# Layer two of an edge block run two turns behind layer one in the source pass of a graph network

**Trace summary.** How to read it: one execution, slowest core, us unless ns; L and a number is a source line. 1 busy time by engine, 2 the same in 40 slices (tenths; PEclk the granted TensorE clock), 3 DMA queues, 4 the chain that set the end, 5 groups by cost and what they waited for, 6 DMA issues and landing times. The chain is left out here.

```text
span 1321.9 us, 20704 instructions
## 1 busy us (share of the span) xinstructions
PE 1007.2 (76%) x5924; PEld 779.5 (59%) x5924; DVE 998.6 (76%) x2441; ACT 307.8 (23%) x781; POOL 839.3 (63%) x824
## 2 busy tenths in 40 slices
PE   0131037999999999999999826788789888877888
PEld 0010024777777777676676615667667677666767
DVE  8888988888788888787788635766767667677674
ACT  0451042233223322232232111111111111111110
POOL 3000056777777777777777077777777777777750
PEclk9995556999999999999999956878988888898889
DMA  1000023788878888888788675888889989898876
GB/s 48 0 0 0 0 57 84 174 215 221 224 196 220 216 212 206 217 217 210 200 209 200 199 133 117 189 192 190 194 188 203 205 184 200 189 198 191 192 155 149
DMA packets 492904, 217.97 MB, mean 165 GB/s; under 512 B 424120, under 2 KB 455836, under 8 KB 492786
## 3 DMA queue, kind: packets, MB, share of 16 engines
q1 hardware_dynamic: 357442, 134.88, 42.8%
q10 hardware_dynamic: 110256, 62.42, 18.0%
q0 software_dynamic: 25088, 19.32, 8.5%
HBM read 136.97 MB, written 79.45 MB: 164 GB/s over the span
## 5 line engine op out<-in xcount | busy, mean ns | idle before, releaser
L576 POOL DMA_INDIRECT xa<-in_edge_attr_dram,gi x392 | 422.6, 1078 | 239.3 <-ACT gi L734 114.1
L595 POOL DMA_INDIRECT xa<-node_table,gi x392 | 400.8, 1022 | 150.2 <-issue 112.2
L1198 DVE BATCH_NORM_STATS2 stat<-xa 128x6 f32<-128x64 f32 x392 | 59.0, 213 | 168.6 <-DMA xa<-node_table,gi 168.5
L719 ACT ACTIVATE hid<-p_z,bias_z 128x512 f32<-128x512 f32 x98 | 113.1, 1154 | 202.2 <-issue 190.2
L1432 PE MATMUL p_g<-ident,hn 128*128 128x128 f32 x196 | 47.4, 330 | 119.4 <-DVE hn L1211 119.1
L767 ACT ACTIVATE sd<-mv,eps_t 128x4 f32<-128x4 f32 x98 | 29.2, 298 | 445.4 <-DVE mv L1203 436.1
L1127 DVE TENSOR_TENSOR_SCAN feats<-c_rows,feats,p_g 64x512 f32<-64x512 f32 x97 | 122.9, 1267 | 5.6 <-PE p_g L1378 2.1
L1140 DVE SCALAR_TENSOR_TENSOR shared<-win,node_of 112x1024 f32<-112x1024 f32 x98 | 117.1, 1195 | 12.5 <-PE p_z L1403 5.4
L1140 DVE SCALAR_TENSOR_TENSOR oneh<-win,node_of 112x1024 f32<-112x1024 f32 x98 | 120.4, 1228 | 6.1 <-DMA win<-records 6.1
L1129 DVE TENSOR_TENSOR_SCAN feats<-c_rows,feats,p_g 32x512 f32<-32x512 f32 x97 | 123.3, 1271 | 1.4
L1408 PE MATMUL p_u<-one 128*128 128x512 f32 x230 | 114.2, 582 | 0.0
(11 more groups left out here) (270 smaller groups left out, 1567.0 us busy)
## 6 DMA issues: line engine op xcount, KB each, us to landing
win<-records SPq DMA_DIRECT2D x980, 28.9 KB
records<-rec ACTq DMA_DIRECT2D x196, 132.0 KB
node_table<-dout SPq DMA_DIRECT2D x49, 512.0 KB, 3.5
din<-in_x_dram SPq DMA_DIRECT2D x48, 512.0 KB
din<-node_table SPq DMA_DIRECT2D x43, 512.0 KB, 4.7
out_dram<-dout SPq DMA_DIRECT2D x43, 512.0 KB
c_rows<-rows_src ACTq DMA_DIRECT2D x141, 128.0 KB
win<-records ACTq DMA_DIRECT2D x588, 28.9 KB
```

Source lines behind the costliest of these rows:

```text
L576: g.indirect_dma_start(out=xa[n % XRING][:, t, 0:FE], out_offset=None, in_=edge_attr, in_offset=bass.IndirectOffsetOnAxis(ap=gi[0][:, BT * ...
L595: g.indirect_dma_start(out=xa[k % XRING][:, t, :], out_offset=None, in_=T, in_offset=bass.IndirectOffsetOnAxis(ap=gi[1][:, BT * n + t:BT * ...
L719: s.activation(hid[n % 2][:, :].rearrange("p (t n) -> p n t", n=P), p_z[n % 2][:, :].rearrange("p (n t) -> p n t", t=BT), ACT.Relu, bias=b ...
```

**Starting point.**

- median of 3 runs: 1327.98 us (1320.27 to 1328.61)
- profiled execution, its own time: 1323.75 us
- span of the profile: 1321.9 us
- TensorE busy: 1007.2 us (76%)
- VectorE busy: 998.6 us (76%)
- GpSimd busy: 839.3 us (63%)
- ScalarE busy: 307.8 us (23%)
- mean granted TensorE clock: 0.883 of full speed

**Reference program.**

```python
def L0(x, edge_index, edge_attr, u, batch, W1, b1, W2, b2):
    row = edge_index[0]                                    # src
    seg_sum = segment_sum(edge_attr, row, num_segments=N)
    seg_max = segment_max(edge_attr, row, num_segments=N)
    cnt = segment_sum(ones((E, 1)), row, num_segments=N)
    seg_mean = seg_sum / maximum(cnt, 1.0)
    seg_max = where(cnt > 0, seg_max, 0.0)
    h = concatenate([seg_sum, seg_max, seg_mean, u[batch]], axis=1)
    h = relu(h @ W1 + b1)                                  # layer one, 97 -> 128
    return h @ W2 + b2                                     # layer two, 128 -> 64

def L1(feat, W, b, src, dst):
    agg = segment_sum(feat[src], dst, num_segments=N)
    return relu(agg @ W.T + b)

h = maximum(layernorm(x), 0.0)
x = x + L0(h, [src, dst], edge_attr, u, 0, W1, b1, W2, b2)
h = maximum(layernorm(x), 0.0)
x = x + L1(h, W, b, src, dst)
```

**Patch.** In each turn of the source pass TensorE does layer two of block n - 2, where it did that of block n - 1; layer one stays at block n. ScalarE's copy of the record and its store, the window loads, the one-hots, the expansion, the addition with the load of `x`, and the store of the sum are all set one turn later. ScalarE's relu (`hidden(n - 1)` in turn n) stays where it is. The destination pass is not changed.

```diff
-SRC_REC, SRC_WIN, SRC_HOT, SRC_EXP, SRC_ADD, SRC_PUT = 1, 3, 5, 6, 7, 9
+SRC_TWO, SRC_REC, SRC_WIN, SRC_HOT, SRC_EXP, SRC_ADD, SRC_PUT = 2, 2, 4, 6, 7, 8, 10
...
                 if valid(n - SRC_EXP):
                     expand(0, n - SRC_EXP)
-                if valid(n - 1):
-                    layer2(n - 1)
+                if valid(n - SRC_TWO):
+                    layer2(n - SRC_TWO)
                 if valid(n):
                     layer1(n)
```

**Predicted.** The prediction took GpSimd's gathers to bound the source pass, about 5.5 us a turn. About +3 us in the drain and -1 in the turns made +2 us, 1329.5 us, 8 times in 10 between 1318 and 1337.

**After the run.** Slower: a run takes 0.76% more time than it did.

| | before | after |
|---|---|---|
| median | 1326.88 us (1317.10 to 1339.00, 25 runs) | 1335.59 us (1327.76 to 1347.84, 25 runs) |
| ratio to before | | 1.0076, 95% interval 1.0053 to 1.0098 |
| profiled execution, its own time | 1323.75 us | 1338.35 us |
| last source gather ends | 722.50 us | 728.12 us |
| first gather of the destination pass starts | 759.83 us | 771.01 us |

The kernel is slower by 0.76%, about 10 us; the medians differ by 8.7 us. A second profile of the changed kernel (last experiment) came out at 1331.00 us, with a drain of 44.7 us and a destination pass of 557.9 us. So the longer drain comes again, and the longer destination pass does not. Of the 14.6 us between the two first profiled executions, 5.6 lie before the end of the last gather, 5.6 in the drain and 3.4 behind it.

What follows compares the result with a forecast made beforehand.

Steps and rivals of the forecast that it cites:

- the 1% that was held most likely: Whole kernel: time within 1% of the kernel before, chance 0.79; faster by over 1% 0.12, slower by over 1% 0.09.
- The sign: Whole kernel: slower, +2 us in all, from about +3 us in the drain and -1 in the turns.
- the steady turns are GpSimd's: Source pass turns: GpSimd's four gathers a block set about 5.5 us a turn; TensorE's removed wait is off the path.
- The 1 us credited to the turns: Source pass turns: TensorE's wait for ScalarE's hidden layer goes away, counted as 0 to 2 us, entered as -1.
- one turn more in the drain, +3 us: Source pass drain: one more expansion and layer two, 4.3 us, about 1.2 us of it coming back; about +3 us.
- 1.2 us of TensorE's wait that would fall away: Source pass drain: TensorE no longer waits there for ScalarE, so about 1.2 us of the added 4.3 come back.
- the step that records, windows and the last addition follow unchanged: Source pass drain: all after the last layer two stays as it was, adding no time; the second pass waits for it.
- The rival that fell: Source pass turns: changed order makes one-hots hold a gather every turn, about 1367 us; given little, slower by over 1% 0.09.
- its figures for a hold in every turn and in none: Source pass turns: a gather held by a one-hot in every turn gives about 1367 us, in none 1290 us.

Runs made afterwards that it cites:

- last experiment: The changed kernel itself, with nothing further altered, timed and profiled a second time against the kernel before: 1332.38 us, ratio 1.0050 (1.0024 to 1.0076).

**Why the prediction was right or wrong.**

The prediction said 1329.5 us, 2 us more than before, within 1318 to 1337. The measured median is 1335.59 us, inside the range, and the ratio of 1.0076 is within the 1% that was held most likely. The sign was right and the size too small: about 10 us by the ratio (7 to 13), 6.6 us in a second timing (1.0050), where 2 had been forecast.

**The main cause is the drain of the source pass.** Between the end of the last source gather and the first gather of the next pass nothing paces the kernel but its own chain. This stretch grew from 37.3 us to 42.9 and, in a second profile, 44.7 us. With the later layer two and the later steps in the last fourteen blocks alone it took 44.3 us, and the kernel lost 0.46% (0.12 to 0.80%), about 6 us. With the new order in the first twelve blocks alone it took 37.3 us, and no loss was seen.

**Right: the steady turns are GpSimd's.** The prediction read that four gathers a block fill the 5.5 us of a turn, so that a TensorE which waits less brings nothing. After the change GpSimd's gathers and the gaps between them still make 398 of 400 us; the 3.4 us that TensorE had waited for the hidden layer are gone, and with 48 steady blocks in the new order the kernel took 1.0004 (0.9978 to 1.0030) of the time before. The 1 us credited to the turns is too small to be seen in this interval.

**Right in kind, short in size: one turn more in the drain, +3 us.** The sum counted one expansion and one layer two more between the last layer one and the last layer two, 4.3 us, less 1.2 us of TensorE's wait that would fall away, 3.1 us. Measured in the first pair of profiles, the time from layer one to layer two grew from 4.06 to 7.70 us, 3.6 us, and layer one itself came 0.2 us later after the last gather: 3.8 us in all. Both terms of the sum were off: one more expansion with its layer two took 3.9 us (745.73 to 749.62), and TensorE's wait for ScalarE in that place had been 0.2 us, not 1.2. In the second profile layer one came 2.4 us later, and so the last layer two 6.0 us.

**Wrong: the step that records, windows and the last addition follow unchanged.** The chain changed its path. Before, it went from the last layer two over its record, ScalarE's window loads and three expansions, and so it did in the two other kernels whose drain took 37 to 38 us; in all profiles with a longer drain its last part went over SyncE's queue. SyncE works through sets of six window loads and the reading of their starts, 4.3 us each, and a set waits for the records of the next block. The layer two of block 94 came 8.1 us after the last gather instead of 2.1, so the set that waits for it began 5.9 us later, and from there the chain ran over SyncE's issues from 741.3 to 760.7 us without a gap. Before, these sets had been 4.6 us apart, so SyncE could win back only 1.1 us of the 5.9. Then came 0.85 us more for the last store with the wait behind it (0.4 in the second profile); less 0.1 elsewhere this is the 5.6 us of the drain. Counted from the last layer two, as the prediction did, it is 3.8 + 1.0 + 0.85 - 0.1: SyncE issued the last loads 8.8 us after it in both profiles, where it had been 7.8. The prediction's drain, "where no gather paces the pass", had another pace that it did not count: SyncE's.

**What the drain's two parts are.** With layer two and its record in their old place and only the loads, one-hots, expansion, addition and store a turn later, the drain took 40.2 us, 2.9 more than before, and the kernel 0.9995 (0.9969 to 1.0021) of the time. So by the profiles a later turn further down costs at most about half of the drain's growth (2.9 of 5.6 to 7.4 us), and the rest hangs on layer two's own delay.

**Left out: the first turns.** The gathers of block 16 started 2.4 to 3.0 us later in the three profiles in which the first blocks had the new order (268.8 to 269.4 us) than in the kernel before (266.4 us); in the four other kernels they started at 266.0 to 267.9 us. The larger part, 2.4 us in both profiles of the changed kernel, comes after GpSimd's longest wait, which ended at 226.49 and 225.86 us (225.90 before): from there to block 16 gathers were held behind one-hots for 4.3 us in all instead of 1.9. With the new order in the first twelve blocks alone the kernel took 1.0011 (0.9983 to 1.0039) of the time, so its part of the loss is not settled: 0 to 3 us fit.

**The rival that fell.** The prediction's strongest way to slower was a worse phase between gathers and one-hots in the steady turns. One kernel seemed to bear it out: with blocks 12 to 83 in the new order and the ends in the old one it lost 0.74%, all of the change's loss. But its drain had grown to 44.9 us, since TensorE had to catch up by one block's work with seven turns left and 0.3 us of slack in each. With the switch back 24 blocks earlier, the loss was gone (1.0004, at most 1.0030). The mechanism of the rival is real, though, and it is the whole scatter of the steady turns. The time of the same 272 gathers is 374.9 to 381.5 us in seven profiles, and what a gather takes over 0.94 us sums to 35.9 to 42.5 us; less this sum all seven took 339.0 to 339.1 us. But the sum does not follow the change: it is 38.5, 41.6 and 42.5 us with the old order in all or most of these turns, 41.1, 39.5 and 42.0 with the new one. Nor are the holds in "about every second turn", as the prediction read them: in the kernel before, 61 gathers in 68 turns were held by more than 0.1 us, by about 0.6 us each, so its figures for a hold in every turn and in none do not follow from the trace.

**What to carry to other kernels.**

Where another engine paces a software pipeline, look for the price of a step moved a turn back where the pacing ends: here it cost nothing measurable in the steady turns (at most 0.3%) and 5.6 to 7.4 us behind them. So count the work that now stands behind the last paced instruction, and follow it to the end over every queue, those that only issue DMAs too. TensorE, with 5.2 us of work in a turn of 5.5, could not catch up in seven turns, so a pipeline should be shortened long before its end, or not be lengthened. And an experiment that switches orders in mid-run must leave time to recover before what it measures, which is seen from the drain and not from the total.

**What the runs showed of the hardware.**

A gather whose issue on GpSimd begins while VectorE builds a one-hot takes until about 0.8 us after that one-hot's end (0.81 to 0.83 us for the held gathers of the steady turns), where it takes 0.94 us by itself. The timeline of the changed kernel (start, length, engine):

```profile
498.70 1.22 DVE L1140 SCALAR_TENSOR_TENSOR oneh<-win,node_of 112x1024 f32<-112x1024 f32 x1
499.02 0.42 SPq L416 DMA_DIRECT2D din<-in_x_dram  x1
499.03 1.72 POOL L576 DMA_INDIRECT xa<-in_edge_attr_dram,gi  x1 [0.31 <-issue]
```

```profile
509.30 1.27 DVE L1140 SCALAR_TENSOR_TENSOR oneh<-win,node_of 112x1024 f32<-112x1024 f32 x1
509.31 0.94 POOL L576 DMA_INDIRECT xa<-in_edge_attr_dram,gi  x1 [0.30 <-issue]
```

The first gather begins 0.33 us after the one-hot and ends 0.83 us after it; the second begins with it and is not held, while the one-hot takes 1.27 us instead of 1.22. Over the 272 steady gathers of the kernel before these holds sum to about 38 us. Not all of it could be won: without them TensorE's 5.2 us a turn would bound the turns of 5.5, an estimate of some 20 us for these 68 turns. The Trainium skill, "SBUF — State Buffer", section "SBUF: two separate sides", says that GpSimd writes the descriptors of its DMAs over a port pair that it shares with VectorE and that is held exclusively for an instruction. It names two kinds of VectorE instructions for that lock: those in a 2-port perf mode, and, against GpSimd instructions that read SBUF, those with two SBUF inputs. No trace here shows which of them the one-hot is; the holds agree with a lock, and that they last 0.8 us beyond the one-hot's end is seen only in the trace.

TensorE's granted clock fell from 1.00 to 0.50, the lower of its two levels (2.4 and 1.2 GHz), in the steady turns too, in a wait of 2.67 us for VectorE's rows (the changed kernel; start, length, then by stretch: us, busy of PE, PEld, DVE, ACT, POOL, granted clock, DMA share, GB/s):

```profile
494.32 1.06 PE L1378 MATMUL p_g<-ident,xa 128*64 128x128 f32 x4 [2.67 <-DVE xa L1115]
...
496.89 3.52 PE L1403 MATMUL p_t<-win,oneh 128*128 128x64 f32 x16
```

```profile
494.30:497.00 2.70, 2.68 (x8) 1.54 (x8) 2.69 (x3) 0.42 (x1) 2.09 (x3) 0.50 0.70 202
...
509.00:514.00 5.00, 5.00 (x34) 3.78 (x33) 4.43 (x6) 1.62 (x3) 3.78 (x5) 1.00 0.64 170
```

The same sixteen matmuls took 3.52 us there and 1.89 us at 1.00. GpSimd went on without a wait, so it cost nothing in that place. The Trainium skill, "TensorE: Matmul & The Clock Gate", section "What's actually happening", gives just these two levels and says that the lower one is the default and that activity releases it; the trace agrees with both, for the mean clock was 0.65 from 492.00 to 494.30 us, where TensorE did nothing, then 0.50, and again 1.00 from 509 us on, after TensorE had worked without a pause. Such stretches came in kernels with the old steady order as well (a granted clock of 0.93 to 1.00 in stretches of 100 us), so they are not the change's doing.
